# Cross-attention in quarters: four heads on 256 queries, max pairs a quarter ahead and in front of the scores

### What does this kernel compute?

```python
B, N, E = (4, 256, 128); H = 16
...
attn = jnp.einsum('bhqd,bhkd->bhqk', qh, kh) * scale
attn = jax.nn.softmax(attn, axis=-1)
out = jnp.einsum('bhqk,bkhd->bhqd', attn, vh)
...
x = x + _L0_xattn_ref(_layernorm(x, axis=-1), ctx_1024, ctx_1024, ...)
x = x + _L0_ffn_ref(_layernorm(x, axis=-1), ...)   # causal attention, then 8 experts
```

### What was edited?

The score pass now goes in 16 quarters of 4 heads on 256 queries, two quarters for each unit of queries held in QU. Scores of the four heads of one key tile are four matmuls of 256 columns into two banks; the exponential still takes 512 columns of one bank. Both matmuls of a max pair stand together, in front of the scores of a key tile. The max pass, the shift rows, the tail tile and the copy of the accumulator are also made by quarters, and the max pass runs one quarter ahead. The last quarter uses the same 512-column exponentials, where the last unit took 1024 columns. The output work of half 0 moves to the last quarter but one, and the early self-attention maxima start at tile 8 of the last quarter, with two slots.

```diff
-LAG = 3
+QW = 256
+QUARTERS = QH // QW
+VB = QW // P
+VUNITS = QUARTERS * UNITS
+QSTEP = STEP * QUARTERS
+SPQ = 1 + 2 * KT
+APQ = 1 + KT
+LAG = 6
...
-        for x in range(QB * PAIRS):
-            items += slot(0, c, x)
+        for x in range(VB * PAIRS):
+            items.append(slot(0, c, x))
...
-    for u in range(UNITS):
+    for v in range(VUNITS):
         for kt in range(KT):
-                items += [("score", u, kt, 0)] + a[:1] + [("score", u, kt, 1)] + a[1:]
-                if kt or u:
-                    items.append(before + (0,))
-                items += [("score", u, kt, 2)] + b[:1] + [("score", u, kt, 3)] + b[1:] + held
-                if kt or u:
-                    items.append(before + (1,))
+            items += take(1)
+            if v == VUNITS - 1:
+                items += EARLY_MAXIMA.get(kt, [])
+            items.append(("score", v, kt))
+            items += held
             held.clear()
+            if kt or v:
+                items.append(("values", v, kt - 1) if kt else ("values", v - 1, KT - 1))
...
-WAY_AT = (3, 4, 11, 12)
-EARLY_FROM = 20
+WAY_AT = tuple((VUNITS - 2, kt) for kt in (5, 8, 12, 18, 24, 27)) + ((VUNITS - 1, 6),)
+EARLY_FROM = 8
...
+                    for r in range(2):
+                        n = score_use(u, kt, r)
+                        exp_tile(n, PRq[:, (KT * u + kt) % QSTEP, r, :, :],
+                                 ps[:, score_bank(n), :].rearrange("p (t q) -> p t q", t=PAIRS))
...
+            def max_pair(u, n, i, qb, t):
+
+                for r in (1, 0):
+                    row = slice(64 * r, 64 * r + 64)
+                    x = pe.matmul(ps[:, use_bank(n) + r, 0:cwidth(i)], QU[row, u % 3, t, qb * P:(qb + 1) * P],
+                                  keys[u // NHALF % 2][row, t, i * CW:i * CW + cwidth(i)], start=True, stop=True,
+                                  tile_position=(64 * r, 0))
+                x.then_inc(S["p1_ready"], 1)
+
+            def scores(v, kt):
+
+                u, n = v // QUARTERS, score_use(v, kt, 0)
+                if n >= 3:
+                    pe.wait_ge(S["exp_done"], n - 1)
...
+                for t in range(PAIRS):
+                    for r in range(2):
+                        row = slice(64 * r, 64 * r + 64)
+                        i = pe.matmul(ps[:, score_bank(n + r), t * QW:(t + 1) * QW],
+                                      keys[u // NHALF % 2][row, t, kt * P:(kt + 1) * P], QU[row, u % 3, t, quarter(v)],
+                                      start=True, stop=True, tile_position=(64 * r, 0))
+                        if t == PAIRS - 1:
+                            i.then_inc(S["s_ready"], 1)
...
+            def values(v, kt):
+
+                g = v // QUARTERS // NHALF
+                pe.wait_ge(S["exp_done"], score_use(v, kt, 1) + 1)
```

More of the change, by code:

```diff
@@ L85, in order1 @@
     items += [("kl", 1)] + key_pieces(2) + [("kl", 2)] + key_pieces(3) + [("kl", 3)]
-    halves = {(1, 6): ("ln", 1), (2, 4): ("nx", 1), (2, 7): ("xt", 1), (3, 1): ("q", 1), (3, 4): ("ql", 1)}
-    slot = lambda u, i, x: [(w, u, i) + divmod(x, PAIRS) for w in ("hi", "lo")]
+    halves = {(5, 1): ("ln", 1), (6, 2): ("nx", 1), (6, 3): ("xt", 1), (7, 0): ("q", 1), (7, 2): ("ql", 1)}
+    slot = lambda v, i, x: ("max", v, i, VB * (v % QUARTERS) + x // PAIRS, x % PAIRS)
     for c in range(CHUNKS):
         tiles = min(4, KT - 4 * c)
-        for x in range(QB * PAIRS):
-            items += slot(0, c, x)
+        for x in range(VB * PAIRS):
+            items.append(slot(0, c, x))
             if c + 4 < CHUNKS:
[L93 to L96, removed]
+                items += {0: key_pieces(c + 4), 2: [("kl", c + 4)]}.get(x, [])
+            if x in (1, 2):
+                items += [("vp", c, k) for k in range(tiles)][2 * x - 2:2 * x]
+            if x == (2 if tiles > 2 else 1):
                 items.append(("v", c))
@@ L100, in order1 @@
     items += [("parts", 0), ("vt", 0)]
-    side = [(u, i, x) for u in range(1, UNITS) for i in range(CHUNKS) for x in range(QB * PAIRS)]
+    side = [(v, i, x) for v in range(1, VUNITS) for i in range(CHUNKS) for x in range(VB * PAIRS)]
     held = []
@@ L107, in take @@
         while side and weight > 0:
-            u, i, x = side.pop(0)
-            got += slot(u, i, x)
+            v, i, x = side.pop(0)
+            got.append(slot(v, i, x))
             weight -= 1 if i < CHUNKS - 1 else 0.5
[L111 to L114, removed]
+            if (i, x) == (CHUNKS - 1, VB * PAIRS - 1):
+                got.append(("parts", v))
+                if v == VUNITS - 1:
+                    held.append(("rows", v))
@@ L115, in take @@
             if (i, x) == (0, 2):
-                held.append(("rows", u - 1))
+                held.append(("rows", v - 1))
         return got
-    items += take(3) + [held.pop()] + take(2 * LAG - 3)
-    for u in range(UNITS):
+    items += take(3) + [held.pop()] + take(LAG - 3)
+    for v in range(VUNITS):
         for kt in range(KT):
[L122 to L128, removed]
-                items += [("score", u, kt, 0)] + a[:1] + [("score", u, kt, 1)] + a[1:]
-                if kt or u:
-                    items.append(before + (0,))
-                items += [("score", u, kt, 2)] + b[:1] + [("score", u, kt, 3)] + b[1:] + held
-                if kt or u:
-                    items.append(before + (1,))
+            items += take(1)
+            if v == VUNITS - 1:
+                items += EARLY_MAXIMA.get(kt, [])
+            items.append(("score", v, kt))
+            items += held
@@ L135, in order1 @@
             held.clear()
-            if u and kt == 0:
-                items.append(("end", u - 1))
+            if kt or v:
+                items.append(("values", v, kt - 1) if kt else ("values", v - 1, KT - 1))
+            if v and kt == 0:
+                items.append(("end", v - 1))
             if kt == 0:
[L139 to L143, removed]
@@ L144, in order1 @@
-    return items + [("values", LAST, KT - 1, 2), ("end", LAST), ("out", LAST)]
-WAY_AT = (3, 4, 11, 12)
-EARLY_FROM = 20
+                items.append(("tail", v))
+            if v and v % QUARTERS == 0 and kt == 1:
+                held.append(("out", v // QUARTERS - 1))
+            if (v, kt) in WAY_AT:
+                items.append(("way", WAY_AT.index((v, kt))))
+    return items + [("values", VUNITS - 1, KT - 1), ("end", VUNITS - 1), ("out", LAST)]
+WAY_PORTS = (0, 1, 4, 5, 6)
+WAY_AT = tuple((VUNITS - 2, kt) for kt in (5, 8, 12, 18, 24, 27)) + ((VUNITS - 1, 6),)
@@ L168 @@
 ITEMS1 = order1()
-SLOTTED1 = [x for x in ITEMS1 if x[0] in ("hi", "rows", "out")]
+SLOTTED1 = [x for x in ITEMS1 if x[0] in ("max", "rows", "out") or x[0] == "way" and x[1] in WAY_PORTS]
 USE1 = {x: n for n, x in enumerate(SLOTTED1)}
-maxima_use = lambda u: USE1["rows", u]
+maxima_use = lambda v: USE1["rows", v]
 output_use = lambda u: USE1["out", u]
@@ L475, in build @@
             ABASE2.append(ABASE2[-1] + kts2(u // NG))
-        ways = [{0: ((1,), S["ot_psum"], 1, S["ot_ready"], 1), 1: ((6,), S["y_ready"], 1, S["x_added"], 1),
-                 4: ((1,), S["nxt_psum"], 1, S["nxt_ready"], 1), 5: ((6, 1), S["qk_proj"], 1, S["qk_f32"], 1),
-                 6: ((0,), S["v2_proj"], 1, S["v2_out"], 1)}, {}]
+        ways = [{}, {}]
+        for k in WAY_PORTS:
+            n = USE1["way", k]
+            ways[0][k] = ((2 * (n % 2), 2 * (n % 2) + 1), S["p1_ready"], n + 1, S["p1_free"], n + 1)
         for k in WAY_PORTS:
@@ L749, in _ @@
[L749 to L762, removed]
+                    kt = item[2]
@@ L772, in _ @@
-                    act.activation(OA[:, :], ps[:, ACC, :], ACT.Copy).then_inc(S["acc_copied"], 1)
+                    act.wait_ge(S["av_done"], APQ * (u + 1))
+                    if u >= QUARTERS and u % QUARTERS == 0:
+                        act.wait_ge(S["p1_free"], output_use(u // QUARTERS - 1) + 1)
+                    act.activation(OA[:, quarter(u)], ps[:, ACC, 0:QW], ACT.Copy).then_inc(S["acc_copied"], 1)
             def post(k, half):
@@ L798, in _ @@
                     if t == 0:
-                        act.wait_ge(S["av_done"], a - STEP + 1)
+                        act.wait_ge(S["av_done"], max(a - STEP + 1, ABASE2[0]))
                     c0 = cols2(half, kt)
@@ L968, in way @@
                 yield
-            second = way(1)
+            first, second = way(0), way(1)
             dve.memset(exp_warm[:, :], 1.0).then_inc(S["warm_set"], 1)
@@ L1000, in _ @@
                        .then_inc(S["k_l"], 1)
-                if what == "lo":
+                if what == "max":
                     i, qb, t = item[2:]
-                    n = USE1["hi", u, i, qb, t]
+                    n = USE1[item]
                     bank = use_bank(n)
@@ L1021, in _ @@
                     dve.wait_ge(S["m0_ready"], n + 1)
[L1022 removed]
+                    dve.tensor_reduce(PM[:, 2 * t:2 * t + 2, qb, u:u + 1], ps[:, 2 * (n % 2):2 * (n % 2) + 2, 0:(qb + 1) * P],
```

(90 more changed lines are left out.)

117 lines of the change are left out of this document (50 added, 67 removed).

### What did one profiled run look like?

The page is one execution under the profiler, slowest core; times in us unless marked ns, Lnnn a source line. Parts: engine busy times, 40 slices in busy tenths (PEclk is TensorE's granted clock), DMA queues, the critical chain, the costliest instruction groups (busy, mean ns, idle before and its releaser), DMA issues.

```text
span 1549.1 us, 26923 instructions
## 1 busy us (share of the span) xinstructions
PE 1428.7 (92%) x11216; PEld 578.3 (37%) x11216; DVE 1240.2 (80%) x1463; ACT 1037.6 (67%) x1842; POOL 115.4 (7%) x144
## 2 busy tenths in 40 slices
PE   4688899999999999999999999999989878888999
PEld 2344333333333333333333333333333434433333
DVE  4899999999999999999999999995444657723433
ACT  1110588888888888888888888887868434553333
POOL 8000500000000000000000003000100210000000
PEclk8665699999999999999999999999999667877999
DMA  8251500000040000012000000000300150000000
GB/s 286 85 176 59 111 1 1 8 1 1 1 93 1 1 8 1 1 36 58 2 1 8 1 1 3 1 1 1 94 16 1 55 163 1 1 1 0 1 1 14
DMA packets 24861, 50.42 MB, mean 33 GB/s; under 512 B 3972, under 2 KB 8716, under 8 KB 24100
## 3 DMA queue, kind: packets, MB, share of 16 engines
q1 hardware_dynamic: 24036, 47.40, 10.6%
q10 hardware_dynamic: 704, 1.31, 0.3%
HBM read 28.77 MB, written 19.93 MB: 31 GB/s over the span
## 4 chain that ended last, share of the span: by engine, by line
DVE 53%; PE 40%; DMA 3%; ACT 2%; issue 2%; SPq 0%; POOL 0%; ACTq 0%; POOLq 0%; DVEq 0%
DVE PM L1006 48%; PE ps L1231 9%; PE ps L1196 6%; PE ps L1588 4%; PE ps L1557 4%; PE ps L1185 3%; PE ps L1546 3%; PE ps L1533 3%; PE ps L1209 2%; PE ps L1505 1%; ACT PR L704 1%; DVE PM L1130 1%; PE ps L1252 1%; PE ps L1317 1%; DMA K<-k2parts 1%
## 5 line engine op out<-in xcount | busy, mean ns | idle before, releaser
L1006 DVE TENSOR_REDUCE PM<-ps 128x2 f32<-128x1024 f32 (+1 forms) x832 | 971.1, 1183 | 35.2 <-PE ps L1185 29.7
L704 ACT ACTIVATE PR<-ps 128x512 f32<-128x512 f32 (+3 forms) x1592 | 841.2, 583 | 202.2 <-PE ps L1196 94.7
L1185 PE MATMUL ps<-KS,QU 64*128 64x512 f32 (+1 forms) x1664 | 573.4, 467 | 37.2 <-DVE PM L1006 26.6
L1196 PE MATMUL ps<-QU,KS 64*128 64x512 f32 x1400 | 512.8, 446 | 0.0
L1231 PE MATMUL ps<-PR,Vf 128*32 128x256 f32 (+1 forms) x6000 | 504.2, 407 | 0.6 <-ACT PR L761 0.6
L1196 PEld LDWEIGHTS ps<-QU,KS 64*128 64x128 f32 x1400 | 211.5, 186 | 288.9 <-ACT PR L704 272.4
L1185 PEld LDWEIGHTS ps<-KS,QU 64*128 64x128 f32 x1664 | 233.8, 195 | 80.8 <-DVE PM L1006 48.5
L1231 PEld LDWEIGHTS ps<-PR,Vf 128*32 128x32 f32 x6000 | 120.0, 108 | 258.0 <-issue 139.3
L761 ACT ACTIVATE PR<-ps 128x1024 f32<-128x1024 f32 x100 | 96.4, 1023 | 23.1 <-PE ps L1209 21.4
L822 ACT ACTIVATE PR<-ps,b1c 128x512 f32<-128x512 f32 x64 | 43.9, 687 | 90.5 <-PE ps L1557 89.4
L1130 DVE TENSOR_REDUCE PM<-ps 128x2 f32<-128x1024 f32 (+3 forms) x64 | 63.6, 1022 | 28.0 <-PE ps L1505 14.9
(11 more groups left out here) (166 smaller groups left out, 709.5 us busy)
## 6 DMA issues: line engine op xcount, KB each, us to landing
kparts<-K SPq DMA_DIRECT2D x24, 512.0 KB, 4.3
KS<-kparts SPq DMA_DIRECT2D x6, 1601.0 KB, 14.5
ctxT<-in_ctxT SPq DMA_DIRECT2D x12, 256.0 KB, 5.5
KS<-kparts SPq DMA_DIRECT2D x24, 128.0 KB, 4.1
q2parts<-flat SPq DMA_DIRECT2D x4, 512.0 KB, 3.3
k2parts<-flat SPq DMA_DIRECT2D x4, 512.0 KB, 5.3
Q<-q2parts SPq DMA_DIRECT2D x4, 512.0 KB, 8.2
K<-k2parts SPq DMA_DIRECT2D x4, 512.0 KB, 8.8
```

The costliest lines, as they stand in the source:

```text
L704: act.activation(dst, src, ACT.Exp).then_inc(S["exp_done"], 1)
L1006: dve.tensor_reduce(PM[:, 2 * t:2 * t + 2, qb, i], ps[:, bank:bank + 2, 0:cwidth(i)], AX.X, ALU.max)\
L1185: return pe.matmul(ps[:, use_bank(n) + r, 0:cwidth(i)], QU[row, u % 3, t, qb * P:(qb + 1) * P], keys[g % 2][row, t, i * CW:i * CW + cwidth ...
L1196: pe.matmul(ps[:, score_bank(n), :], keys[(u // NHALF) % 2][row, t, kt * P:(kt + 1) * P], QU[row, u % 3, t, :], start=True, stop=True, til ...
```

### What were the times without the change?

| what | value |
|---|---|
| median of 3 runs | 1549.08 us (1542.8 to 1551.23) |
| profiled execution, its time | 1550.82 us |
| its span in the profile | 1549.1 us |
| busy: PE, VectorE, ScalarE | 1428.7, 1240.2, 1037.6 us |
| 200 to 400 us: PE, VectorE, ScalarE busy | 198.85, 196.06, 173.44 us |
| 100 to 150 us: PE, VectorE, ScalarE busy | 43.66, 49.68, 4.88 us (granted clock 0.55) |
| 1150 to 1200 us: PE, VectorE, ScalarE busy | 46.34, 23.02, 41.44 us |

### Faster or slower?

Slower: a run takes 0.9% more time than it did.

The changed kernel took 1561.08 us (median of 4 runs, 1552.15 to 1565.41) against 1547.95 us before (median of 4), a ratio of 1.009 with a 95% interval of 1.0058 to 1.0122: slower by about 13 us. The profiled execution of the changed kernel, 1552.15 us with a span of 1550.4, was the fastest of its four, so its end stands 9 us earlier than in a typical run.

A forecast was written before the change was run, and what follows sets the result against it. The score pass was taken as a loop with VectorE, TensorE and ScalarE nearly full: start 125, fifteen quarters 1035, output work 8, last quarter 72 and 350 behind the pass sum to 1590 us, range 1520 to 1640.

The forecast's parts named there:

- Slower: Sign for the whole kernel: chance 0.68 slower, 0.10 within 0.5%, 0.22 faster by over 0.5%.
- The start: Before the first score tile: 52 max pairs fewer in front give back 51 us, so scores start at 125 us.
- The cost of a step: Score loop, one key tile: rises from 1.23 to between 1.31 and 1.33 us, so a quarter with maxima costs 69.
- the forecast chain: Score loop: values wait for both exponentials, then max pair, four scores and exponentials follow; about 2.65 us over two steps.
- Two more weight loads a step: Score loop on TensorE: two more weight loads were named, with no time given for them.
- The output work beside the maxima: Score pass, VectorE: output work now standing beside maxima adds 8 us.
- The last quarter: End of the score pass: the quarter with the early maxima takes 72 us.
- The rest: Behind the score pass: some 350 us stay as they are.
- The strongest rival: Score loop: matmul pairs overlap better, VectorE returns to 1.13 us, quarters cost 62, kernel 1505 us; faster had chance 0.22.

### Why was the prediction right and wrong?

**The main cause of the outcome.** The kernel became 13 us slower because a start 56.0 us earlier was paid for twice. The first 14 quarters took 32.8 us more than the 7 units that they replace, mainly because a step over one key tile and 256 queries took 1.27 us and not 1.23, and the last two quarters together took 158.2 us against 120.6 for the last unit, 37.6 more. The sum is +14.4 us at the end of the score pass. Of the 37.6 us, 20.3 are what the quarter with the output work (layer norms, projections, the split of queries and keys) took beyond an ordinary one; with that work moved out of it, it took 17.7 us less. The other 17.3 are the two quarters without it, 66.7 + 71.2 us against 120.6; the last unit before had wider exponentials and no maxima of the cross-attention beside them, and no run divides this part. Both losses were moved by experiments. With the old interleaved order put into the quarters, each score bank waiting alone, the kernel took 1547.3 us, 1.0021 of before, its interval holding 1: its first 14 quarters took 19 us more than the units of before, its last two 39, and with the start 56 earlier the pass ended where it did before. With a part of VectorE's output work left out, the quarter that holds it fell from 87.0 to 76.6 us. These pieces rest on one profiled execution of each kernel, and that the part behind the pass is on average as long as before is inferred from the medians, not shown.

**Slower: right. The size: wrong by a factor of three.** The forecast was 1590 us, 42 more than measured before; it came out at 1561, inside the range of 1520 to 1640, but only 13 more.

**The start: right.** The forecast took 52 of 104 max pairs off the front, at 1.13 us each, less something for the key projection, and put the first scores at 125 us. They stood at about 120.

**The cost of a step: the step of the forecast that failed, a real chain mis-sized and not alone.** The forecast was that the step would rise from 1.23 to 1.31 or more, as values, max pair, two banks of scores and two exponentials form one chain over two steps: 0.06 + 0.56 + 0.33 + 0.5 + 1.2 = 2.65 us. The trace shows that chain with 0.05 + 0.57 + 0.83 + 1.09 = 2.54. So 0.83 was met to the hundredth, and the failing term was the last one: two exponentials back to back take 1.09 us and not 1.2. The row was there, 2.26 us for four, and the forecast rounded it up. The forecast used 1.31 us a step where 1.27 was measured, and so 69 us for an ordinary quarter that took 66.7: fifteen times 2.3 is 34 us too much. (By its own figures 50 steps at 1.31 make a quarter of 70, and 2.65 us for two steps is 1.325; the sum took the lower value each time.) The start, 5 us earlier than forecast, and the output work, 12 us dearer, nearly make up the rest: -34 - 5 + 12 is -27 us, and 1590 to 1561 is -29.

**What the forecast didn't see: a second loop.** The scores of a tile need two banks of three, so they wait for the first exponential of the tile before: 0.60 for it, 0.05 until the score weights are loaded, 0.60 until the next exponential, 1.25 us. With everything else the same, in the old order, only the wait for both banks put back took the step from 1.24 to 1.25 us and the kernel from 1547.3 to 1556.0. With the values moved two tiles back, which breaks the forecast chain, the step fell only from 1.27 to 1.25. The changed kernel has the same floor in its last quarter, where the max pairs are gone, which halves TensorE's columns of scores and maxima. Its timeline there:

```profile
1204.45 1.09 ACT L704 ACTIVATE PR<-ps 128x512 f32<-128x512 f32 x2 [0.16 <-PE ps L1197]
1205.10 0.30 PEld L1197 LDWEIGHTS ps<-QU,KS 64*128 64x128 f32 x4 [0.60 <-ACT PR L704]
...
1205.70 1.08 ACT L704 ACTIVATE PR<-ps 128x512 f32<-128x512 f32 x2 [0.16 <-PE ps L1197]
```

A step still takes 1.25 us, and here the wait is in the open: the weight loads sit idle for 0.60 us until ScalarE has left the bank. So of the 0.035 us that a step lost to 1.235, about 0.02 goes when the values chain is broken and the rest is the bank loop. The Trainium skill, page "Perfetto Trace Analysis", section "Optimization Strategy", says that a gap that comes back step after step on the engine that should be saturated can mean too little SBUF or PSUM for the next tile; the 0.60 us before the loads in every step of the last quarter, which ends when ScalarE has left the bank, agrees. And the Trainium skill's page "TensorEngine Tiling (Array Packing)", section "Restrictions and Gotchas", says that different row tiles write to different PSUM banks and can't use one bank at the same time. No run here tests that; the kernel keeps to it, with the heads of the upper and of the lower 64 rows in two banks.

**Two more weight loads a step: no cost found.** The forecast named them without a price. The loads' busy time rose from 578 to 724 us, yet the two variants that kept them and loosened the loops, by a shorter exponential or by the old order, ran at 1.235 and 1.24 us a step, the pace of before.

**The output work beside the maxima: missed.** The forecast gave 8 us. The quarter took 87.0 us where an ordinary one took 66.7, so 20.3. The 8 us had no row behind them. VectorE has little slack there (busy for 795.93 of the 840 us from 200 to 1040), and the work comes in runs during which no reduce is done. The changed kernel's timeline on VectorE, TensorE and ScalarE, around one of them:

```profile
1070.61 4.62 DVE L999 TENSOR_REDUCE PM<-ps 128x2 f32<-128x1024 f32 x4
1075.14 0.16 DVE L866 TENSOR_SCALAR nt<-ve 128x4 int32<-128x4 int32 x1
...
1080.39 0.17 DVE L845 TENSOR_SCALAR ve<-mv 128x4 f32<-128x4 f32 x1
1080.59 3.49 DVE L999 TENSOR_REDUCE PM<-ps 128x2 f32<-128x1024 f32 x3
```

```profile
1081.87 0.80 PE L1182 MATMUL ps<-KS,QU 64*128 64x512 f32 x2 [4.84 <-DVE PM L999]
...
1084.03 0.79 PE L1182 MATMUL ps<-KS,QU 64*128 64x512 f32 x2
```

```profile
1083.19 1.09 ACT L704 ACTIVATE PR<-ps 128x512 f32<-128x512 f32 x2 [5.60 <-PE ps L1197]
```

From 1075.14 to 1080.59 VectorE normalises rows. Both max slots stay full, TensorE stands in front of the next max pair for 4.84 us, and since that pair now comes ahead of the scores, ScalarE starves for 5.60 us. Behind the stop TensorE's granted clock was 0.50 from 1080 to 1085 us, the lower of its two levels (1.2 GHz), and the next step took 2.16 us (1081.87 to 1084.03) instead of 1.27. A second such stop, 4.33 us long, was followed by a clock of 0.66 from 1095 to 1100 us. Added up over the four slow steps the low clock cost 3 us, an estimate from these starts. With the normalisations left out, 7 us of VectorE's work, the clock stayed at 1.00 and the quarter became 10.4 us shorter, which fits 7 and 3. What makes up the other 10 us of the 20 is not shown. From 1110.54, 16 reduces in a row at 1.14 us each catch up in part. Before, the same work stood in the last unit, where no maxima were left. Moving it there again didn't help the quartered kernel: the last quarter but one fell from 87.0 to 69.3 us, the last rose from 71.2 to 95.0, and the whole took 1564 us. In half a unit the output work, its way through memory and the early maxima no longer fit one behind the other. That is the price of a short last piece.

**The last quarter: right,** 72 forecast, 71.2 measured between copies. **The rest:** the forecast kept 350 us for what follows; the profiled execution took 337 at a higher granted clock (0.85 against 0.79), but the median of the runs doesn't show these 13 us.

**The strongest rival** was that the loops would fit and VectorE fall back to 1.13 us a reduce, for 1505 us (its own quarters of 62 us add up to 1485). They did not fit, and even with the loops loosened the step stopped at 1.235. What holds that last pace, TensorE's own work or a further loop, no run here separates.

### What carries over to other kernels?

Halving the unit of a software pipeline halves what stands alone in front of it, but it also halves the time at the end in which other work can hide: add up what hid in the last unit, with its round trip through memory, before counting the gain. When two results are made together, their banks are also waited for together; with three banks and two needed, the loop is one read, plus one full production, and its length can be read from the trace as the distance from a consumer's start to its next. An item at the head of an in-order queue, here the max pair ahead of the scores, passes every delay of its consumer on to all that stands behind it, and here both stops of TensorE, of 4.84 and 4.33 us, were followed by some steps at a lower clock on top.

### What did the hardware show that was not expected?

Two exponentials of 0.60 us each, back to back, take 1.09 us: the second starts about 0.1 us before the first is recorded as done. Four in the loop of before take 2.26. A chain of short instructions on one engine is shorter than the sum of their durations.

VectorE's reduce of 1024 columns is recorded with nearly the same length everywhere, 1.21 us in the row of 28 at the start of the kernel before and 1.23 in its loop. But in that row one starts every 1.13 us, before the one ahead is recorded as done, and in a row of 16 of the changed kernel every 1.14. In the loop of before one starts every 1.23, without a gap and without that overlap, and in the loop of the changed kernel every 1.26 (7.57 us for 6), where TensorE and ScalarE set the step. A row without idle time is not yet an engine at its limit: its best rate elsewhere in the same trace says more.
